# Rotary sum of the heads moved from VectorE to GpSimd, with an SBUF copy of the projection, and two VectorE steps of the experts swapped

**Trace summary.** How to read it: one execution, slowest core, us unless ns; L and a number is a source line. 1 busy time by engine, 2 the same in 40 slices (tenths; PEclk the granted TensorE clock), 3 DMA queues, 4 the chain that set the end, 5 groups by cost and what they waited for, 6 DMA issues and landing times. The chain is left out here.

```text
span 2199.1 us, 40883 instructions
## 1 busy us (share of the span) xinstructions
PE 2038.6 (93%) x13314; PEld 1813.4 (82%) x13314; DVE 1639.0 (75%) x3105; ACT 1363.7 (62%) x2735; POOL 873.5 (40%) x821
## 2 busy tenths in 40 slices
PE   8999969999999999999999999899938999999990
PEld 6888858988889988889888998688828999999980
DVE  5899967877678776787767876466637888888874
ACT  3677756766567665676666766322217778778771
POOL 1000013333233332333323332077765777777760
PEclk9999979999999999999999999999959999999995
DMA  7555563110431105301062000666628999999987
GB/s 240 191 214 216 215 237 121 68 61 17 148 117 50 58 21 171 109 30 58 21 230 92 25 25 20 264 236 234 226 75 254 298 298 292 296 297 298 296 217 246
DMA packets 142293, 361.90 MB, mean 165 GB/s; under 512 B 17824, under 2 KB 35360, under 8 KB 137504
## 3 DMA queue, kind: packets, MB, share of 16 engines
q1 hardware_dynamic: 109344, 292.34, 37.7%
q0 software_dynamic: 32768, 67.26, 12.7%
HBM read 223.62 MB, written 136.05 MB: 164 GB/s over the span
## 5 line engine op out<-in xcount | busy, mean ns | idle before, releaser
L601 PE MATMUL p_S<-p_kT,p_q 128*128 128x512 f32 (+3 forms) x1920 | 475.5, 378 | 25.9 <-DMA p_q<-qk_scratch 19.4
L601 PEld LDWEIGHTS p_S<-p_kT,p_q 128*128 128x128 f32 x1920 | 325.2, 191 | 75.3 <-issue 21.8
L793 POOL TENSOR_SCALAR p_prob<-p_prob,p_inv 128x128 f32<-128x128 f32 (+7 forms) x256 | 192.6, 752 | 468.6 <-DVE p_inv L741 468.6
L793 POOL TENSOR_SCALAR p_prob<-p_prob,p_inv,p_part 128x1024 f32<-128x1024 f32 x128 | 153.6, 1200 | 494.4 <-DVE p_inv L746 494.4
L613 PE MATMUL p_TP<-p_ident,p_prob 128*128 128x128 f32 x2176 | 304.0, 274 | 1.8 <-DVE p_pT1l L752 1.8
L1488 POOL DMA_INDIRECT sum_scratch<-p_y,p_tokT x128 | 236.0, 1843 | 84.3 <-ACT p_y L1352 64.4
L730 DVE TENSOR_REDUCE p_nmax<-p_S 128x1 f32<-128x1024 f32 (+7 forms) x256 | 251.7, 983 | 22.9 <-PE p_S L601 21.8
L613 PEld LDWEIGHTS p_TP<-p_ident,p_prob 128*128 128x128 f32 x2176 | 245.7, 141 | 26.0 <-DVE p_pT1l L752 5.6
L688 ACT CAST p_pT1h<-p_TP 128x512 fp32r<-128x512 f32 (+3 forms) x320 | 154.8, 526 | 153.0 <-PE p_TP L613 152.8
L688 ACT CAST p_pT0h<-p_TP 128x512 fp32r<-128x512 f32 (+3 forms) x320 | 155.2, 527 | 149.8 <-PE p_TP L613 148.5
L632 PE MATMUL p_O<-p_pT0h,p_v 128*128 128x256 f32 x1088 | 227.6, 293 | 6.0 <-DVE p_pT0l L752 6.0
(11 more groups left out here) (214 smaller groups left out, 4545.0 us busy)
## 6 DMA issues: line engine op xcount, KB each, us to landing
p_w_raw<-in_gu SPq DMA_DIRECT2D x64, 768.0 KB, 6.9
qk_scratch<-p_qout SPq DMA_DIRECT2D x80, 512.0 KB, 2.6
o_scratch<-p_oT SPq DMA_DIRECT2D x128, 256.0 KB, 2.1
p_ot<-o_scratch SPq DMA_DIRECT2D x32, 1024.0 KB, 7.2
p_q<-qk_scratch SPq DMA_DIRECT2D x15, 2048.0 KB, 9.3
p_w_raw<-in_gu SPq DMA_DIRECT2D x64, 256.0 KB, 8.4
v_scratch<-p_vout SPq DMA_DIRECT2D x16, 512.0 KB, 3.2
p_t_raw<-in_dn SPq DMA_DIRECT2D x32, 256.0 KB, 8.4
```

The costliest lines, as they stand in the source:

```text
L601: mm = nc.tensor.matmul(out, x, y, start=(n == 0), stop=(n == 2))
L793: nc.gpsimd.tensor_scalar(prob[k][:, cols], prob[k][:, cols], inv[:, k:k + 1], scale, ALU.mult, ALU.mult).then_inc(normed, 1)
```

**Old kernel.**

| | us |
|---|---|
| median of 3 executions | 2200.89 (2198.38 to 2201.5) |
| the profiled execution, its time / its span | 2200.89 / 2199.1 |
| PE busy | 2038.6 (93%) |
| DVE (VectorE) busy | 1639.0 (75%) |
| ACT (ScalarE) busy | 1363.7 (62%) |
| POOL (GpSimd) busy | 873.5 (40%) |
| PE in the heads' projection, 100 to 180 us | 80.00 of 80 |
| POOL in the same stretch | 0.00 of 80 |

**Reference program.**

```python
q = (x @ Wq + bq).reshape(B, T, H, HD)          # T = 2048, H = 16, HD = 128
k = (x @ Wk + bk).reshape(B, T, HKV, HD)        # HKV = 4
q, k = _rope(q, cos, sin), _rope(k, cos, sin)   # (a*c - b*s, a*s + b*c) on pairs
...
gu = jnp.einsum('ech,ehf->ecf', xe, gate_up_proj)   # 64 experts, 256 rows each
g, u = jnp.split(gu, 2, axis=-1)
h = jax.nn.silu(g) * u
ye = jnp.einsum('eci,eih->ech', h, down_proj)
y = jnp.sum(y_flat.reshape(-1, K, H) * topw.reshape(-1, K)[..., None], axis=1)
```

**Modification.** In the projection ScalarE now also writes `pq` plus bias to a new SBUF tile `qb`, ahead of the two exchanged halves. VectorE multiplies `qb` (no longer `pq` with the bias) by the cosine, and no longer makes the sum `qr`; GpSimd makes it. VectorE's own copy of the bias goes. TensorE may overwrite a `pq` tile once ScalarE has read it (`q_swap`), where it had to wait for VectorE's products (`q_prod`). In the experts VectorE's subtract `gate_up_lo(e + 3)` now comes before `rows(e)`.

```diff
--- before.py
+++ after.py
@@ -90,8 +90,8 @@
         cosT, sinT = sb("cosT", [P, T]), sb("sinT", [P, T])
         w_raw = [sb(f"w_raw{k}", [P, NC * P + 1]) for k in range(2)]
         bias = [sb(f"bias{k}", [P, 1]) for k in range(2)]
-        bias_v = [sb(f"bias_v{k}", [P, 1]) for k in range(2)]
         w_s = [[sb(f"w{k}{s}", [P, NC * P], F32R) for s in "hl"] for k in range(2)]
+        qb = [sb(f"qb{k}", [P, 512]) for k in range(2)]
         sw = [sb(f"sw{k}", [P, 512]) for k in range(2)]
         rc = [sb(f"rc{k}", [P, 512]) for k in range(2)]
         rs = [sb(f"rs{k}", [P, 512]) for k in range(2)]
@@ -213,7 +213,7 @@
                             pe.wait_ge(hi_kept, (t + 1) * NB // NT)
                             pe.wait_ge(lo_kept, (t + 1) * NB // NT)
                         else:
-                            pe.wait_ge(q_prod, n * NT + t - NT + 1)
+                            pe.wait_ge(q_swap, n * NT + t - NT + 1)
                         for m, (a, b) in enumerate(split3(w_s[k], xT)):
                             for c in range(NC):
                                 last = nc.tensor.matmul(pq[t][:], a[:, c * P:(c + 1) * P],
@@ -270,6 +270,7 @@
                 half = HD // 2
                 if t == 0:
                     act.wait_ge(w_hi, n + 1)
+                nc.scalar.activation(qb[t % 2][:], pq[t][:], ACT.Identity, bias=bias[k][:])
                 nc.scalar.activation(sw[t % 2][0:half, :], pq[t][half:P, :], ACT.Identity, bias=bias[k][half:P])
                 nc.scalar.activation(sw[t % 2][half:P, :], pq[t][0:half, :], ACT.Identity, bias=bias[k][0:half]
                                      ).then_inc(q_swap, 1)
@@ -351,26 +352,17 @@
                 step(i, False)
             def weights_lo(n, k):
                 dve.wait_ge(w_hi, n + 1)
-                nc.vector.tensor_copy(bias_v[k][:], w_raw[k][:, NC * P:])
                 nc.vector.tensor_tensor(w_s[k][LO][:], w_raw[k][:, 0:NC * P], w_s[k][HI][:].bitcast(F32), ALU.subtract
                                         ).then_inc(w_lo, 1)
 
-            def rotate(q, n, head, t, first):
-
+            def q_products(q, t, early):
+
+                dve.wait_ge(q_swap, q + 1)
+                if not early:
+                    dve.wait_ge(q_rot, q - 1)
                 k, cols = t % 2, slice(t * 512, (t + 1) * 512)
-                if t == 0:
-                    dve.wait_ge(w_lo, n + 1)
-                dve.wait_ge(q_swap, q + 1)
-                nc.vector.scalar_tensor_tensor(rc[k][:], pq[t][:], bias_v[head][:], cosT[:, cols], ALU.add, ALU.mult)
+                nc.vector.tensor_tensor(rc[k][:], qb[k][:], cosT[:, cols], ALU.mult)
                 nc.vector.tensor_tensor(rs[k][:], sw[k][:], sinT[:, cols], ALU.mult).then_inc(q_prod, 1)
-
-            def join(q, t, first):
-
-                k = t % 2
-                if not first:
-                    dve.wait_ge(q_hi, q - (NT - 1))
-                wait_alone(dve, passed, q_prod, q + 1)
-                nc.vector.tensor_tensor(qr[t][:], rc[k][:], rs[k][:], ALU.add).then_inc(q_rot, 1)
 
             def q_lo_part(q, k, t):
                 dve.wait_ge(q_hi, q + 1)
@@ -387,14 +379,13 @@
                 for k in range(2):
                     n = i * 2 + k
                     for t in range(NT):
-                        rotate(n * NT + t, n, k, t, first and k == 0)
+                        q_products(n * NT + t, t, first and k == 0 and t < 2)
                         if t >= 2:
                             q_lo_part(n * NT + (t - 2), k, t - 2)
                         elif k > 0:
                             q_lo_part(n * NT + (t - 2), 0, t + NT - 2)
                         elif not first:
                             q_lo_part(n * NT + (t - 2), 1, t + NT - 2)
-                        join(n * NT + t, t, first and k == 0)
                         if t == 0 and not (last and k == 1):
                             weights_lo(n + 1, 1 - k)
 
@@ -414,6 +405,17 @@
                                           ).then_inc(hi_kept, 1)
 
             loop(pool, NB // 2, keep_hi)
+
+            def sum_products(i, first):
+                for k in range(2):
+                    for t in range(NT):
+                        q = i * (2 * NT) + (k * NT + t)
+                        pool.wait_ge(q_prod, q + 1)
+                        if not (first and k == 0):
+                            pool.wait_ge(q_lo, q - (NT - 1))
+                        nc.gpsimd.tensor_tensor(qr[t][:], rc[t % 2][:], rs[t % 2][:], ALU.add).then_inc(q_rot, 1)
+
+            loop(pool, NH // 2, sum_products)
 
 
 def stage_attend(nc, passed, ident_d, mask_d, qk_d, v_d, o_d, wo, wo_raw, wo_in):
@@ -1458,9 +1460,9 @@
                     turn_lo(e + 2)
                 if e + 1 < E:
                     hidden_lo(e + 1)
-                rows(e)
                 if e + 3 < E:
                     gate_up_lo(e + 3)
+                rows(e)
                 if e + 2 < E:
                     down_lo(e + 2)
                 if e % 2 == 1 and e + 1 < E:
```

**After the run.** New time over old: 1.0144, so slower.

The changed kernel takes 2232.36 us (2230.7 to 2233.51, 4 executions) against 2200.88 us before: 31.5 us more, ratio 1.0144, 95% interval 1.0132 to 1.0156. The prediction, 2256 us with a range of 2225 to 2280 us, had the direction right and the time in its range, but forecast 55 us where 31.5 came.

A forecast was written before the change was run, and what follows sets the result against it. VectorE and GpSimd, their times added to about 3.4 us a block, were to bound the projection above TensorE's 2.73 us. 2200.9 + 54 (80 blocks) + 2 (experts) gave about 2256 us, range 2225 to 2280 us.

The forecast's parts named there:

- ScalarE's added pass: Head projections: a full-width activation of about 0.68 us a block brings ScalarE to 2.80 us; if only it binds, near 2208 us.
- TensorE is the limit before, with VectorE close behind: Head projections before the change: TensorE busy all 80.00 us, 2.73 us a block; VectorE 77.43 us, 2.64 us a block.
- The two engines exclude each other: Head projections: GpSimd's add and VectorE operations reading two SBUF tensors do not run side by side, so their times add.
- A block takes 2.0 us of VectorE, 1.29 us of the add and a hand-over, 3.4 us in all, 54 us over 80 blocks: Head projections: VectorE and GpSimd add to 3.3 us, about 3.4 with hand-overs, against TensorE's 2.73; costs 54 us.
- The experts lose 2 us: Experts: VectorE's weight subtract waits for ScalarE's cast and the row scaling waits behind it; 2 us put on that.

**Why the kernel became slower, and where the prediction was off.**

**The main cause.** GpSimd's add of two SBUF tensors and a VectorE operation with two SBUF inputs do not run at the same time. The change put the sum on GpSimd and, with it, made all three of VectorE's operations in a block read two SBUF tensors. Each add then stopped VectorE for 1.10 us (the cosine product took 1520 ns on average where the same shape takes 680), VectorE became the limit at 3.0 us a block where TensorE had set 2.75, and the attention behind the projection started 25.0 us later: 20 us in 80 blocks and 5 us in their drain. With the product reading PSUM again, and TensorE waiting for that product as before the change, the kernel took 2212.8 instead of 2232.4 us, and the attention started 21.3 us earlier; with a second add on GpSimd that nobody waits for, it took 2317.4 us, 1.06 us more for each add. The other 3.7 us before the attention are ScalarE's added pass, which is the limit once the collision is gone; without it, and with only the sum moved, the attention started as early as before the change. Another 7 us came from the experts.

The Trainium skill's page "SBUF — State Buffer", section "SBUF: two separate sides", describes the port pair that VectorE and GpSimd share as "an exclusive lock, not a bandwidth split": a VectorE operation in a two-port mode, or one with two SBUF inputs against a GpSimd operation that reads SBUF, excludes GpSimd's, and the one that starts first has the pair for its whole instruction. The traces agree on who is held: 1520 ns on average with two SBUF inputs, and never more than 753 ns with one operand from PSUM. As to how long, the hold measured here, 1.06 to 1.11 us, is shorter than the 1.29 us that the add lasts in the profile.

**Point by point.**

- *TensorE is the limit before, with VectorE close behind.* Right: with the sum alone moved off VectorE, TensorE issued 351 matmuls in 80 us where it had issued 352, and the time of the stage did not move. Relieving VectorE had nothing to give.
- *The two engines exclude each other, seen from one long add (2.52 us for 1.29) and one long cast (1.09 us for a tiny one) elsewhere in the trace.* Right, and the step that set the direction, though it rested on two instances in a stage that the change does not touch. The cast has a single input, so it bears on the collision but not on the rule of two SBUF inputs; that rule is what the runs added.
- *A block takes 2.0 us of VectorE, 1.29 us of the add and a hand-over, 3.4 us in all, 54 us over 80 blocks.* This term was mis-sized: the block took 3.0 us, and the blocks cost 20 us. Two parts were too large. The add holds VectorE for 1.10 us, not for its own length of 1.29: in the trace before, the add that had waited ended 1.15 us after the VectorE operation, a number that the prediction names and did not use. And back-to-back VectorE operations start 0.60 us apart though each lasts 0.68, so its share was 1.9 us (3.0 less 1.10), with no hand-over on top. Since only what stands above TensorE's 2.75 us counts, 0.4 us too much in 3.4 us became a factor of more than two in the cost.
- *ScalarE's added pass would bring it to 2.8 us a block, just over TensorE, and by itself cost 6 us.* Right in kind and near in size. With the pass kept and the collision gone ScalarE took 2.77 us a block and waited for nobody; TensorE, ahead of it in its four PSUM tiles, kept its pace, so the pass showed only in the drain, 3.7 us by the traces.
- *The drain of the projection was not in the sum.* It cost 5 us: the last subtract ended 10.1 us behind the last matmul, where it had been 5.4 us, since TensorE ran ahead into its four PSUM tiles and VectorE, at 3.03 us a block, still had the blocks behind it to do.
- *The experts lose 2 us, as the subtract waits for ScalarE's cast and the scaling waits behind it.* Right in kind, too small: with the order put back the kernel took 2225.6 us, 6.7 us less. The 2 us were put without a count. The wait comes in each pair of experts: VectorE's subtracts of the low parts for the down product end 0.24 us later against the transposes, TensorE's down product starts right behind them, and there are 31 pairs.

The terms left out and those made too small (5 us of drain, 5 us in the experts) offset part of the 34 us by which the blocks were overrated, so the time fell into the range although the effect was overstated by three quarters. That is luck: with the blocks at their 20 us and the other terms as forecast, the sum is 2223 us, below the range. (The terms 2200.9 + 54 + 2 make 2256.9 us, where 2256 was written.)

**What to carry to other kernels.**

Before an operation goes to GpSimd, list what VectorE will do at the same time and which of those operations read two SBUF tensors; their times add, so take the price as a sum, and an operand left in PSUM as the way out of it. One input is no proof of safety: a tiny one-input cast lasted 1.09 us under an add here, while a one-input statistics operation under another add was not held (0.69 us). Price such a collision by how long it holds the other engine (the distance between starts in a timeline), and subtract the slack under the engine that sets the pace before multiplying. When an operation in an engine's order is swapped with one that waits, look for what used to fill the wait, and in which iterations somebody stands right behind the end of that order. Take an engine's pace from the distance between its starts and from what it waits for: in the run with the product back on PSUM, ScalarE at 78.58 us busy of 80 looked as if it had time left, and had none.

**What the runs showed of the hardware.**

- A VectorE operation that is kept from the SBUF by GpSimd counts as busy in the profile: its length grows from 680 to about 1780 ns, and no wait is listed for it (idle 0.0 before it). An engine that lost work and shows 100% busy is the sign.
- The add on GpSimd alone lasts 1.29 us (128x512 float32), and it holds VectorE for 1.06 to 1.11 us. The Trainium skill's "GPSIMD Engine Reference", section 3.1, measures 4497 ns for an add with N = 2048 in float32; a quarter of it, an estimate for 512, would be 1.12 us, and the 1.29 us of the trace are more than that.
- The collision is avoidable by the kind of operand: with one operand in PSUM the product in the same place took 748 ns, and one of 0.73 us ran through wholly under an add.
- An engine can be the limit while the one before it shows no gap: with ScalarE at 2.77 us a block TensorE stayed busy for all 80.00 us, and the lag came out as 3.7 us behind the last block.
